# Expert outputs laid out by token and summed on TensorE and VectorE; router stage cut by tile, gate/up parts moved

**Trace summary.** One profiled execution on the slowest core, in us unless ns is written; L12 is line 12 of the kernel. 1 busy time (PEld: TensorE's weight loads), 2 busy tenths in 40 slices (PEclk: granted clock), 3 DMA queues, 4 the chain that ended last, 5 costly groups with the idle time before them and its releaser, 6 DMA issues.

```text
span 434.5 us, 7073 instructions
## 1 busy us (share of the span) xinstructions
PE 369.7 (85%) x2024; PEld 285.5 (66%) x2024; DVE 281.3 (65%) x768; ACT 212.6 (49%) x609; POOL 162.4 (37%) x198
## 2 busy tenths in 40 slices
PE   5977999999999319799999999597899999999800
PEld 5656888877777217355488568456688887777600
DVE  5494777777777667975145302748577777777757
ACT  1653667655554107627513325254576665555231
POOL 5008855406666240210000000104876514656533
PEclk9998999999999858989999999698999999999965
DMA  7993377544222570000000100100222201222294
GB/s 246 403 407 123 87 235 248 162 146 146 85 87 85 190 231 4 0 2 0 0 1 2 48 0 2 47 3 26 84 87 85 84 26 51 84 76 97 86 328 155
DMA packets 25573, 46.27 MB, mean 106 GB/s; under 512 B 3648, under 2 KB 16064, under 8 KB 25536
## 3 DMA queue, kind: packets, MB, share of 16 engines
q1 hardware_dynamic: 19392, 29.03, 19.8%
q0 software_dynamic: 6144, 16.79, 11.8%
HBM read 34.27 MB, written 11.53 MB: 105 GB/s over the span
## 4 chain that ended last, share of the span: by engine, by line
PE 72%; DVE 11%; ACT 5%; DMA 5%; issue 2%; POOL 2%; SPq 1%; ACTq 0%; DVEq 0%; POOLq 0%
PE bank L541 27%; PE bank L554 12%; PE bank L660 6%; PE bank L667 5%; DVE x_tok L1219 4%; PE bank L639 4%; PE bank L437 3%; DMA arena<-y_rows 3%; PE bank L550 3%; PE bank L524 3%; PE bank L463 2%; PE bank L631 2%; PE bank L472 2%; DVE arena L1243 1%; DMA y_rows<-arena,y_row 1%
## 5 line engine op out<-in xcount | busy, mean ns | idle before, releaser
L541 PE MATMUL bank<-w_gu,arena 128*128 x504 | 135.0, 391 | 3.7 <-ACT arena L816 2.2
L541 PEld LDWEIGHTS bank<-w_gu,arena 128*128 128x128 f32 x504 | 85.6, 189 | 25.1 <-issue 10.5
L383 POOL DMA_INDIRECT arena<-n_rows,x_row x64 | 64.4, 1006 | 71.4 <-DVE x_row L1116 42.1
L397 POOL DMA_INDIRECT y_rows<-arena,y_row x64 | 62.2, 972 | 59.5 <-DVE arena L1176 57.0
L1176 DVE SCALAR_TENSOR_TENSOR arena<-arena,again,bank 128x256 f32 x126 | 60.5, 480 | 25.7 <-PE bank L554 25.6
L554 PE MATMUL bank<-w_d,arena 128*128 x252 | 75.3, 380 | 0.7 <-ACT arena L820 0.7
L1145 DVE TENSOR_SCALAR arena<-bank 128x256 f32<-128x256 f32 x126 | 53.5, 425 | 34.1 <-PE bank L541 32.3
L816 ACT COPY arena<-arena 128x256 f32 x124 | 50.2, 405 | 28.8 <-ACT arena L795 25.8
L824 ACT ACTIVATE arena<-arena 128x128 f32<-128x128 f32 x126 | 39.0, 309 | 47.2 <-DVE arena L1145 44.3
L373 POOL TENSOR_TENSOR rstd<-var_eps,neg_half 128x4 f32<-128x4 f32 (+1 forms) x11 | 11.6, 1059 | 115.6 <-DVE var_eps L1008 96.8
L554 PEld LDWEIGHTS bank<-w_d,arena 128*128 128x128 f32 x252 | 47.7, 190 | 7.9 <-ACT arena L820 1.6
(11 more groups left out here) (156 smaller groups left out, 442.6 us busy)
## 6 DMA issues: line engine op xcount, KB each, us to landing
w_gu<-in_wgu SPq DMA_DIRECT2D x16, 512.0 KB, 7.5
arena<-y_rows SPq DMA_DIRECT2D x16, 512.0 KB, 5.7
w_d<-in_wd SPq DMA_DIRECT2D x16, 256.0 KB, 8.3
n_rows<-n_tok SPq DMA_DIRECT2D x4, 512.0 KB, 5.6
w_sq<-in_wsq SPq DMA_DIRECT2D x5, 256.0 KB
x_tok<-in_x SPq DMA_DIRECT2D x2, 512.0 KB, 4.0
arena<-n_rows,x_row POOLq DMA_INDIRECT x64, 2.7
w_key<-in_wkey SPq DMA_DIRECT2D x2, 512.0 KB
```

The lines of the kernel that those rows point to most:

```text
L383: nc.gpsimd.indirect_dma_start(out=xs[:, s % XRING, :], out_offset=None, in_=n_dram, in_offset=bass.IndirectOffsetOnAxis(ap=x_row[:, s:s + ...
L397: nc.gpsimd.indirect_dma_start(out=y_dram, out_offset=bass.IndirectOffsetOnAxis(ap=y_row[:, s:s + 1], axis=0), in_=y_all[:, s, :], in_offs ...
L541: mm = pe.matmul(bank[2 + u][:, 0:2 * I], xsT[:, u, k, :], w_gu[:, bass.ds(e, 1), k, :], start=(k == 0), stop=(k == KD - 1))
```

**Timings so far.**

- time, median of 3 runs: 436.52 us (436.5 to 438.6)
- the profiled execution: its own time / span in the trace: 436.28 us / 434.5 us
- mean granted TensorE clock: 0.939
- busy: TensorE / VectorE / ScalarE / GpSimd: 85% / 65% / 49% / 37%
- chain that ended last: TensorE / VectorE / DMA: 72% / 11% / 5%
- expert loop 1, 35 to 141 us: TensorE busy, clock: 103.86 us, 0.99
- first combine and what follows, 141 to 184 us: TensorE / VectorE busy, clock: 23.51 / 33.66 us, 0.80
- middle block, 184 to 255 us: TensorE busy, clock: 69.34 us, 0.98
- second router, 255 to 308 us: TensorE / VectorE busy, clock: 43.57 / 26.39 us, 0.90
- expert loop 2, 308 to 408 us: TensorE busy, clock: 99.51 us, 1.00
- last combine, 408 to 434.5 us: TensorE / VectorE busy, clock: 3.01 / 18.22 us, 0.64
- DMA rate, 11 to 33 us (expert weights, 512 KB loads): 403 and 407 GB/s
- DMA rate, 415 to 424 us (expert outputs, 512 KB loads): about 348 GB/s

**Computes.**

```python
def ffn(flat):                                   # flat [1024, 256]
    scores = sqrt(softplus(flat @ router_w.T))   # 32 experts
    idx = top_k(scores + expert_bias, 4)
    topv = scores[idx] / (scores[idx].sum() + 1e-20)
    out = sum over the 4 chosen e: topv[e] * swiglu(flat; gate_w[e], up_w[e], down_w[e])
    return out + swiglu(flat; shared_gate_w, shared_up_w, shared_down_w)
    # swiglu: (silu(clip(x @ wg.T)) * clip(x @ wu.T)) @ wd.T, clip at +-7

def attn(x):
    h = layernorm(x) * g1 + b1; hh = h shifted by one token
    k, v, r = (h * m + hh * (1 - m)) @ W for three m and W
    x = x + sigmoid(r) * wkv(k, v) @ Wo.T        # wkv is elementwise here
    h = layernorm(x) * g2 + b2; hh = h shifted by one token
    kv = silu((h * m + hh * (1 - m)) @ Wkey.T) @ Wval.T
    return x + sigmoid((h * m + hh * (1 - m)) @ Wcr.T) * kv

x = x + 0.5 * ffn(layernorm(x))
x = x + attn(layernorm(x))
x = x + 0.5 * ffn(layernorm(x))
```

**Modification.**

- `y_rows` has the four choices of one token next to each other, so that one partition of a tile's load reads 4 KB in one piece instead of four pieces of 1 KB. The first mixture has room for all eight tiles; only tile 4's load has a wait (for the probabilities).
- Of each tile's four choices two or three are summed on TensorE: ScalarE makes diagonal matrices of the probabilities, and matmuls with them add into the PSUM bank that already holds the shared expert's output. VectorE adds the others to `x_tok`, and then the bank. ScalarE's and GpSimd's sums go away. `x_tok` is stored in five groups instead of eight.
- The dummy matmuls (`warm`) before the first turn of the middle block go away, others are added; TensorE's order in the middle block changes in two places.
- The last step of the middle block, the normalisation and the turns of tiles 6 and 7 go tile by tile; VectorE takes tiles 4 and 5 before the softplus and the choice of the first four tiles; tiles 4 to 7 are chosen together. The four parts of the shared gate/up are spread over the router, the last of them under the ranking.

```diff
-NORM_GROUPS = (((0, 4), (4, 8)), ((0, 4), (4, 6), (6, 8)))
+NORM_GROUPS = (((0, 4), (4, 8)), ((0, 4), (4, 6), (6, 7), (7, 8)))
 ROUTE_GROUPS = (((0, 8),), ((0, 4), (4, 6), (6, 8)))
 TURN_GROUPS = (((0, 2), (2, 4), (4, 6), (6, 8)), NORM_GROUPS[1])
-TURN_BANKS = ((0, 2, 5, 0), (0, 6, 6))
+TURN_BANKS = ((0, 2, 5, 0), (4, 6, 6, 6))
 FIRST_TURN = (0, 8)
 DVE_TURNS = (2, 3)
 ACT_COPIES = KD * len(TURN_GROUPS[0]) - len(DVE_TURNS)
 LOGIT_BANKS = ((4,), (4, 5, 4))
 FIRST_NORM = (0, 6)
 FIRST_ROUTE = (0, 1)
-POOL_SUMS = ((1,), (0, 3, 5))
-DVE_SUMS = tuple(tuple(t for t in range(NT) if t not in pools) for pools in POOL_SUMS)
-OUT_ORDER = (0, 1, 2, 4, 3, 6, 5, 7)
+CHOICE_GROUPS = (((0, 8),), ((0, 4), (4, 8)))
+FIRST_CHOICE = (0, 1)
+SOFTPLUS_NEEDED = ((1,), (2, 4))
+VALUE_BANKS = ((4, 4, 5, 5), (2, 2, 3, 2))
+PE_CHOICES = ((3, 2, 3, 2, 2, 2, 2, 2), (3, 3, 3, 2, 3, 2, 2, 2))
+SUM_GROUPS = ((0, 2), (2, 4), (4, 6), (6, 7), (7, 8))
+SUM_BANKS = (0, 1, 5, 6, 7)
...
-    y_choices = y_dram.rearrange("(k t p) d -> p t k d", k=K, p=P)
+    y_choices = y_dram.rearrange("(t p k) d -> p t k d", k=K, p=P)
...
-                if f == 0:
-                    if t >= YRING:
-
-                        sp.wait_ge(*summed(f, t - YRING))
-                    place = yg[:, t % YRING]
-                else:
-                    place = yg_all[:, t]
-                sp.dma_start(place, y_choices[:, t]).then_inc(y_in[t], 16)
+                if f == 0 and t == HT:
+
+                    sp.wait_ge(prob_ready, 1)
+                sp.dma_start(outputs_of(f, t), y_choices[:, t]).then_inc(y_in[t], 16)
...
-            for t in OUT_ORDER:
-                sp.wait_ge(*summed(1, t))
-                sp.dma_start(out_rows[:, t, :], x_tok[:, t, :]).then_inc(out_done, 16)
-            sp.wait_ge(out_done, 16 * NT)
+            for g, (lo, hi) in enumerate(SUM_GROUPS):
+                sp.wait_ge(bank_added, len(SUM_GROUPS) + g + 1)
+                sp.dma_start(out_rows[:, lo:hi, :], x_tok[:, lo:hi, :]).then_inc(out_done, 16)
+            sp.wait_ge(out_done, 16 * len(SUM_GROUPS))
...
-            def sums(f):
-
-                pool.wait_ge(sh_added, 4 * (f + 1))
-                for n, t in enumerate(POOL_SUMS[f]):
-                    pool.wait_ge(y_weighted, K * (f * len(POOL_SUMS[0]) + n + 1))
-                    outputs = yg[:, t % YRING] if f == 0 else yg_all[:, t]
-                    for count in (K // 2, K // 4):
-                        link(nc.gpsimd.tensor_tensor(outputs[:, 0:count], outputs[:, 0:count], outputs[:, count:2 * count], ALU.add))
-                    nc.gpsimd.tensor_tensor(x_tok[:, t, :], x_tok[:, t, :], outputs[:, 0, :], ALU.add).then_inc(pool_summed, 1)
...
-            def shared_gate_up(f, half):
-
-                for g in range(2):
-                    for k in range(KD):
-                        mm = pe.matmul(bank[2 * half + g][:], w_gu[:, E, k, g * I:(g + 1) * I],
-                                       nT[:, k, 1 + half * HALF:1 + (half + 1) * HALF],
-                                       start=(k == 0), stop=(k == KD - 1))
-                mm.then_inc(sh_gu_done, 1)
+            def shared_part(half, g):
+
+                for k in range(KD):
+                    mm = pe.matmul(bank[2 * half + g][:], w_gu[:, E, k, g * I:(g + 1) * I],
+                                   nT[:, k, 1 + half * HALF:1 + (half + 1) * HALF],
+                                   start=(k == 0), stop=(k == KD - 1))
+                if g:
+                    mm.then_inc(sh_gu_done, 1)
...
-                warm(40, 5)
+                if f == 0:
+                    warm(40, 5)
+                else:
+                    shared_part(1, 1)
+                    warm(12, 5)
...
-                def shared_down(f, b):
+                def shared_down(f, g):
 
                     pe.wait_ge(sh_h_ready, 2 * (f + 1))
-                    for t in range(2):
-                        mm = pe.matmul(bank[b][:, t * D:(t + 1) * D], sh_hT[:, (2 * b + t) * P:(2 * b + t + 1) * P], w_d[:, E, :],
-                                       start=True, stop=True)
-                    mm.then_inc(sh_y_done, 1)
+                    lo, hi = SUM_GROUPS[g]
+                    for t in range(lo, hi):
+                        pe.matmul(bank[SUM_BANKS[g]][:, t % 2 * D:(t % 2 + 1) * D], sh_hT[:, t * P:(t + 1) * P], w_d[:, E, :],
+                                  start=(t == lo), stop=False, skip_group_check=True)
 
                 pe.wait_ge(sh_clipped, 2 * (f + 1))
                 warm(16)
@@ -610,16 +620,31 @@
                     if j < last:
                         shared_down(f, 0)
                     down(j, j % 2, recent[j])
-                for b in range(1, 4):
-                    shared_down(f, b)
-
+                shared_down(f, 1)
+                shared_down(f, 4)
+                pe.wait_ge(y_added, (f + 1) * NPAIR)
+                shared_down(f, 2)
+                shared_down(f, 3)
+                warm(40 + 30 * f, 4)
+
+            def combine(f):
+
+                for g, (lo, hi) in enumerate(SUM_GROUPS):
+                    for t in range(lo, hi):
+                        pe.wait_ge(diag_ready, f * len(weighed[0]) + weighed[f].index((t, PE_CHOICES[f][t] - 1)) + 1)
+                        pe.wait_ge(y_in[t], 16 * (f + 1))
+                        for k in range(PE_CHOICES[f][t]):
+                            mm = pe.matmul(bank[SUM_BANKS[g]][:, t % 2 * D:(t % 2 + 1) * D], diagonal(f, t, k), outputs_of(f, t)[:, k, :],
+                                           start=False, stop=(k == PE_CHOICES[f][t] - 1), skip_group_check=True)
+                        mm.then_inc(pe_summed, 1)
...
-
-            pe.wait_ge(var_ready, 3)
-            warm(30)
+            combine(0)
             turn(0)
-            warm(60)
+            warm(40, 4)
             pe.wait_ge(attn_in, 16 * ATTN_PIECES)
-            for m in range(3):
-                project(m, 0)
+            project(0, 0)
+
+            pe.wait_ge(bank_added, len(SUM_GROUPS))
+            project(1, 0)
+            project(2, 0)
             turn(1)
             output_proj(0)
 
+            project(1, 1)
             pe.wait_ge(z_added, 2)
             project(0, 1)
-            project(1, 1)
             turn(2)
             project(2, 1)
 
@@ -710,26 +737,33 @@
 
             pe.wait_ge(a_ready, 2 * KD)
             pe.wait_ge(kk_silu, KH)
-            value(0, range(2), 4)
+            value(0, range(2))
             turn(3)
-            value(0, range(2, 4), 4)
+            value(0, range(2, 4))
             receptance(1, 2)
             key(1)
 
+            turn_tokens(1, 0)
             pe.wait_ge(kk_silu, 2 * KH)
-            turn_tokens(1, 0)
             pe.wait_ge(sr_done, 4)
-            value(1, range(2), 2)
+            value(1, range(2))
             logits(1, 0)
-            value(1, range(2, 4), 2)
+            value(1, (2,))
             turn_tokens(1, 1)
+
+            pe.wait_ge(x_added, 3)
+            value(1, (3,))
+            pe.wait_ge(turned_copied, ACT_COPIES + KD * 6)
+            turn_tokens(1, 2)
             logits(1, 1)
-            warm(20)
-            turn_tokens(1, 2)
+            shared_part(0, 0)
             logits(1, 2)
-            for half in range(2):
-                shared_gate_up(1, half)
+            turn_tokens(1, 3)
+            logits(1, 3)
+            shared_part(0, 1)
+            shared_part(1, 0)
             mixture(1)
+            combine(1)
...
-            def weight(f):
+            def diagonals(f):
 
                 act.wait_ge(prob_ready, f + 1)
-                for t in POOL_SUMS[f]:
-                    act.wait_ge(y_in[t], 16 * (f + 1))
-                    outputs = yg[:, t % YRING] if f == 0 else yg_all[:, t]
-                    for k in range(K):
-                        nc.scalar.activation(outputs[:, k, :], outputs[:, k, :], ACT.Copy, scale=prob[:, t, k:k + 1]).then_inc(y_weighted, 1)
+                if f == 0:
+
+                    act.wait_ge(scattered, 16 * ST)
+                for t, k in weighed[f]:
+                    nc.scalar.activation(diagonal(f, t, k), ident[:], ACT.Copy, scale=prob[:, t, k:k + 1]).then_inc(diag_ready, 1)
 
             mixture(0)
-            weight(0)
+            diagonals(0)
...
-                nc.vector.scalar_tensor_tensor(out=y_row[:], in0=bank[4][:, ST:2 * ST], scalar=float(T), in1=x_row[:],
+                nc.vector.scalar_tensor_tensor(out=y_row[:], in0=x_row[:], scalar=float(K), in1=bank[4][:, ST:2 * ST],
...
-                for b in range(4):
-                    dve.wait_ge(sh_y_done, 4 * f + b + 1)
-                    xv = x_tok[:, 2 * b:2 * b + 2, :].rearrange("p t d -> p (t d)")
-                    nc.vector.scalar_tensor_tensor(out=xv, in0=bank[b][:], scalar=0.5, in1=xv, op0=ALU.mult, op1=ALU.add).then_inc(sh_added, 1)
-                dve.wait_ge(sh_added, 4 * (f + 1))
-
-            def combine(f, tiles):
-
-                at = {}
-                for k in range(K):
```

(210 more changed lines are left out.)

23 lines of the change are left out of this document (10 added, 13 removed).

**Forecast.** Bound by chains between engines: expert-output loads then VectorE in the combines, VectorE's order then shared gate/up on TensorE in the middle. Gains 6.5, 6 and 6.5, together 19 us off 436.5, less 1 us: 418.5 us, range 411 to 428.

**After the run.** New time over old: 0.9529, so faster.

| | before | after |
|---|---|---|
| time, median | 436.85 us (4 runs, 436.5 to 438.6) | 416.06 us (4 runs, 415.54 to 418.71) |
| ratio to before, 95% interval | | 0.9529 (0.948 to 0.9577) |
| span of the profiled execution | 434.5 us | 414.6 us |
| mean granted TensorE clock | 0.939 | 0.992 |
| DMA packets | 25573 | 19381 |

The account below looks back on a forecast made before the run.

Parts of the forecast that it names:

- the router's term: Middle stage: addition of tiles 4 and 5 first, half of gate/up in gaps or under the ranking; gain 6 us.
- the first combine's sum: First combine: earlier loads, fewer VectorE additions and no dummies, less a wait for tile 7; gain 6.5 us.
- The last combine's term: Last combine: VectorE keeps up with the loads, last tile lands at about 424, span ends near 428; gain 6.5 us.
- the one for the clock: 1 us left as a loss for a lower TensorE clock and for 38 diagonals of about 0.3 us on ScalarE.
- earlier loads: First combine: with four choices together, 4 KB a partition, the fourth tile was expected 1.2 us sooner.
- fewer additions: First combine: two additions and one bank addition on VectorE behind the fourth tile instead of seven additions; 1.5 us less.
- no dummies: First combine: the 30 dummy matmuls before the turn go; 3.4 us less.
- a wait for tile 7: First combine: TensorE's wait for tile 7 before the turn takes back about 0.5 us.
- fewer additions between the mixes: First combine, later: VectorE does fewer additions between the mixes; about 1 us gained.
- The way to slower: Combines and middle stage: eight loads share queues and land together, one merged choice waits; about 442 us, chance of slower 0.03.

**Why the prediction was right, and where its terms were off.**

The forecast was 418.5 us with a range of 411 to 428; measured were 416.06 us. The direction and the router's term held, and the first combine's sum came out, though not by its parts. The last combine's term missed, and so did the one for the clock, in opposite directions; that the total is within 2.5 us is partly luck.

The main cause: the kernel is 20.8 us faster mostly because work that others wait for no longer stands behind VectorE's queue. With VectorE's order in the second router put back alone (softplus and choice of the first tiles ahead of the addition of tiles 4 and 5), the kernel took 425.67 us, 9.6 us more; the router itself went from 27.07 back to 35.66 us, against 34.78 before the change, so 8.6 us are the order's, and 1.6 us came in the first combine, which that edit leaves as it is. With one choice per tile summed on TensorE instead of two or three, the kernel took 421.76 us, 5.7 us more. The rest is small: gate/up together again 2.0 us, the layout by choice 1.5 us, the dummies left out 2.2 us, each within overlapping intervals. These losses need not add up, as the pieces lean on each other. No run put back alone the four buffers of the first combine (loads of tiles 4 to 7 waiting for sums), the choice of tiles 6 and 7 apart from 4 and 5, or TensorE's order in the middle block; what is said of these below is read from the two traces only.

1. *Router: "the addition first and half of gate/up in gaps or under the ranking", gain 6 us.* Right, somewhat low: the router's stage fell by 7.7 us. The prediction gave both causes one term. The runs part them: the order is worth 8.6 us there and the gate/up's place about 2, which only shows once the order is right, because gate/up then becomes the next thing in the way. With the four parts together the count came 3.3 us behind the end of the choice; up to 1.9 us of this were TensorE's clock, at 0.50 from 269.5 to 272.8 us (the four parts took 8.81 us, in the kernel before 6.95 us).

2. *First combine: gain 6.5 us* from earlier loads (1.2), fewer additions (1.5), no dummies (3.4), less a wait for tile 7 (0.5), and fewer additions between the mixes (1). The sum came out, 6.2 us, but not by these parts. The variance of the first half was ready 3.8 us sooner (157.25 against 161.01 us), where 2.7 were forecast: the fewer additions gave the 1.5 us, and the fourth tile landed 7.5 us after the first issue instead of 9.9, which is 2.4 us and twice the term (1.4 to 2.6 us over the six runs with 4 KB pieces). From there to the end of the turn the gain was 0.8 us (4.15 against 4.94 us), where 2.9 were forecast. The term that failed is the 3.4 us for the dummies: they lay on the chain, but the last of the normalised rows that the turn also needs was ready only at 164.25 us, beside the dummies' end at 164.44. VectorE's rows, before and after:

```profile
162.87 1.38 DVE L1004 TENSOR_SCALAR arena<-x_tok,mv,rstd 128x256 f32<-128x256 f32 x4
158.58 1.38 DVE L1038 TENSOR_SCALAR arena<-x_tok,mv,rstd 128x256 f32<-128x256 f32 x4 [0.42 <-POOL rstd L391]
```

Had the turn followed those rows, its last two of eight matmuls (0.24 us each there) would have ended at about 164.75 instead of 165.95 us: 1.2 us at most, an estimate from these rows. After the change it was TensorE's own sum of tile 7, done at 160.62 us, that the turn waited for, with the rows ready at 159.96. The rest, 1.5 us, came behind the turn. That two wrong parts made the right sum is luck.

3. *Last combine: gain 6.5 us, as the last tile "should land at about 424".* This is the step that failed most: the stage gave 3.8 us. The prediction took 12.1 us from the first issue (411.93) to the last tile; TensorE began on it after 14.5 us (395.88 to 410.42). The kernel before had needed no longer: its last tile landed 14.3 us after the first issue (411.93 to 426.25 us), and scaled by the rates alone, from 348 to about 405 GB/s, that gives 12.3 us, an estimate close to the forecast's. The rate was reached, but tiles came 1.3 us apart with two steps of 2.4 to 2.6 us (400.39 to 402.95 and 406.75 to 409.14), and stores of the first results share the queues from 404 us. With pieces of 1 KB in the changed kernel the last tile landed after 14.8 us, with 4 KB after 13.7 to 14.4 us. So the layout gave 0.4 to 1.1 us on the last tile, and most of the stage's gain came from the split: with one choice on TensorE it took 24.8 us instead of 22.05. Why the two steps occur was not settled; the second also stands in the first combine (156.01 to 158.29 us), where no store runs.

4. *1 us left for a lower TensorE clock and the diagonals.* For the clock the sign was wrong: the mean granted clock rose from 0.939 to 0.992. Before, TensorE was idle from 144.8 to 161.06 us and its clock at 0.50 from 150 to 166 us. It idled again for 2.75 us ahead of the output projection, whose 16 matmuls took 5.15 us with a clock of 0.76 from 184 to 190 us; after the change it idled 1.22 us there, and they took 3.72 us at 1.00:

```profile
183.99 5.15 PE L639 MATMUL bank<-w_sq,arena 128*128 128x256 f32 x16 [2.75 <-DVE arena L1270]
177.91 3.72 PE L664 MATMUL bank<-w_sq,arena 128*128 128x256 f32 x16 [1.22 <-DVE arena L1305]
```

This 1.4 us is part of 2.9 us that the middle block gave and that the forecast did not have; another 0.6 us is the wait before the next projection (0.78 us, now 0.23), since a matmul group that does not need that result stands in front of it, and 0.7 us the turn moved ahead of a wait for ScalarE. In the last combine the clock is no cause: with the additions back on VectorE and dummies that held the clock at 1.00, it was as slow as without them (24.6 against 24.8 us). In the first combine it matters somewhat: in an execution with the same program up to there and a clock of 0.50 from 150 to 156 us, the stage was 1.6 us longer (36.99 against 35.39 us), as VectorE waited 1.9 us for TensorE's sums. What the diagonals cost no run shows.

5. *The way to slower, all loads landing together, about 442 us.* It did not occur: in the last combine tile 0 was there 3.3 us after the first issue, the others followed 1.2 to 2.6 us apart, and the router's stage became 7.7 us shorter with the merged choice of four tiles in it.

Forecast 19 less 1 makes 18 us; measured 6.2 + 2.9 + 7.7 + 3.8 less 0.7 in the other stages makes 19.9 us in the traces. The surplus of the middle block and the router covers what the last combine lacked, and nothing in the forecast foresaw the middle block's.

**What to carry to other kernels.**

When an engine's queue holds two independent chains, put first the piece that another engine waits for: moving one addition ahead of one choice was worth 8.6 us in its stage, more than any other part that was put back alone. Before a piece of the chain is priced at its full length, look for the second input of what follows it: 3.4 us of dummies could give back 1.2 us at most, because the other input came 0.2 us before their end. And a load's time is its landing, not its bytes over the rate: in the last combine a rate up by some 15% moved the last of eight tiles by 0.4 to 1.1 us of 14.8. Before a small difference between two traces is given to an edit, compare two runs whose program is the same in that stage: here they differed by up to 1.6 us in the first combine.

**What the runs showed of the hardware.**

Loads of 512 KB with 4 KB in one piece moved at about 400 GB/s, with 1 KB pieces at about 350, both in this kernel and at the same place. The Trainium skill ("DMA: Bandwidth & Descriptors", section "Why small descriptors are slow (HBM only)") names a fixed overhead per packet; the direction agrees. Issuing eight such loads in the last combine took SyncE 3.73 us with 4 KB pieces and 7.66 us with 1 KB ones, by the queue's own rows in the timeline; with 4 KB it was up to 5.4 us in other runs.

TensorE's clock is not the same in every execution of the same code: in the run with only the router's order changed, it was 0.50 from 150 to 156 us, in the changed kernel 1.00, though the instructions up to there are the same. TensorE had idled 3.01 us ahead of its first sum in the one and 2.13 us in the other. In the one with the lower clock SyncE took 5.38 us to issue the eight loads, against 3.79 us, and the first tile landed 4.2 us after the first issue, against 3.3 us.
